# A scan and a mixture of experts in one kernel: experts' slots grouped three batches and one, and rows of C broadcast by TensorE

## The diff under test

The second layer's groups become batches i = 0, 1, 2 (12 tiles, 31 slots) and i = 3 (4 tiles, 15 slots), instead of two times two batches (23 slots each). For i = 2 and 3 the rows of C are no longer stored and reloaded: VectorE splits B and C together into three bf16 parts, TensorE multiplies the row's picking column with them into one of the three banks (cbc), and ScalarE copies the bank to the same buffer. The SCHEDULE is new throughout; its last lines stand here. Three small changes of buffers go with it.

```diff
--- before.py
+++ after.py
@@ -55,7 +55,7 @@
 TAPS = 4
 HID1 = 512
 HC = HID1 // P
-GROUPED = [[0, 1], [2, 3]]
+GROUPED = [[0, 1, 2], [3]]
 NG = len(GROUPED)
 GT = [TB * len(group) for group in GROUPED]
 SLOTS = [n * TOPK + E - 1 for n in GT]
@@ -85,78 +85,77 @@
 
 
 SCHEDULE = """
...
-cload.3.14 decay.3.13 decay.3.14 sum.3.5 drive.3.13 step.3.13 slot_y.42 bcast.3.13 slot_t.45 slot_h.44 cmul.3.11
-drive.3.14 slot_h.45 cmul.3.12 slot_y.43 slot_y.44 slot_y.45 wt.2 bcast.3.14 step.3.14 sum.3.6 sum.3.7 mix.0
-decay.3.15 cload.3.15 gate1.3.1 sum.3.8 sum.3.9 cmul.3.13 drive.3.15 gather.2.0 bcast.3.15 cmul.3.14 sum.3.10
-sum.3.11 mix.1 step.3.15 sum.3.12 sum.3.13 scan_out.3 wt.3 sum.3.14 sum.3.15 wo1.2 wb.2 done.0 done.1 cmul.3.15
-wb.3 wo1.3 mix.2 gather.3.0 done.2 mix.3 done.3
...
+slot_y.36 decay.3.12 sum.3.5 slot_h.37 step.3.9 gather.1.0 cbc.3.12 bcast.3.11 slot_t.39 cmul.3.9 decay.3.13
+slot_y.37 drive.3.10 step.3.10 drive.3.11 step.3.11 slot_h.38 bcast.3.12 slot_h.39 cmul.3.10 drive.3.12 sum.3.6
+step.3.12 cbc.3.13 slot_t.40 slot_y.38 gather.2.0 slot_t.41 slot_y.39 slot_h.40 slot_t.42 decay.3.14 mix.0
+slot_h.41 bcast.3.13 cmul.3.11 sum.3.7 bcast.3.14 slot_t.43 cmul.3.12 slot_y.40 drive.3.13 sum.3.8 mix.1
+cbc.3.14 slot_h.42 done.0 slot_t.44 slot_y.41 decay.3.15 step.3.13 slot_h.43 slot_y.42 bcast.3.15 drive.3.14
+slot_h.44 sum.3.9 step.3.14 cmul.3.13 cmul.3.14 slot_t.45 slot_y.43 drive.3.15 cbc.3.15 slot_h.45 step.3.15
+cmul.3.15 slot_y.44 slot_y.45 gather.3.0 done.1 sum.3.10 wt.3 sum.3.11 wo1.2 sum.3.12 gate1.3.1 wb.3 sum.3.13
+mix.2 done.2 scan_out.3 sum.3.14 mix.3 sum.3.15 wo1.3 done.3
 """
 
 
@@ -175,10 +174,11 @@
     "score": "act", "attn": "dve", "wout": "dve", "sh_out": "act", "pair_in": "dve", "oct": "act",
     "pair_h": "dve", "pair_sum": "dve", "u1": "act", "gate1": "act", "xproj": "act", "dt": "act", "wo1": "dve",
     "rank1": "dve", "count0": "dve", "count1": "dve", "slot_t": "act", "slot_h": "act", "slot_y": "act",
-    "wt": "act", "wb": "act",
+    "wt": "act", "wb": "act", "cbc": "act",
 }
 BANKS = 3
 WARM = 22
+C_BY_PE = {2, 3}
 N_SET, N_MADE = 17, 7
 
 
@@ -209,9 +209,8 @@
         row = sb("row", [P, R_END])
         skip = wb[:, B_W1:B_W2].rearrange("p (h c) -> p h c", h=HV)
         ident = sb("ident", [P, P])
-        w8 = sb("w8", [P, NT, E])
         b2_diag = wb[0:TB * E, B_W13:B_W13 + TB * D]
-        pick_state = sb("pick_state", [3 * 2 * NS, NS], BF16)
+        pick_state = sb("pick_state", [3 * 2 * NS, 2 * NS], BF16)
         upper = sb("upper", [P, P], BF16)
         ones = sb("ones", [P, P], BF16)
         before4 = sb("before4", [P, GROUPS, GROUPS], BF16)
@@ -264,6 +263,7 @@
 
 
         lg = sb("lg", [P, 2, NT, E])
+        w8 = lg[:, 0, :, :]
         sc = sb("sc", [P, NT, E])
         sel_s = sb("sel_s", [P, NT, E])
         red = sb("red", [P, NT])
@@ -285,7 +285,7 @@
         cnt = sb("cnt", [P, E])
         cum = sb("cum", [P, E + 1])
         ge = sb("ge", [P, NT * TOPK, E + 1])
-        bc_mid = ge[0:NS, :, :].rearrange("p n e -> p (n e)").bitcast(BF16)[:, 0:S]
+        bc_mid = ge[0:2 * NS, :, :].rearrange("p n e -> p (n e)").bitcast(BF16)[:, 0:S]
         seg = sb("seg", [P, NT * TOPK, E])
         ab = sb("ab", [P, TOPK, P])
         ntile = sb("ntile", [P, E])
@@ -455,7 +455,7 @@
 
             for item in order:
                 kind, m = item[0], item[-1]
-                if kind == "xproj":
+                if kind == "xproj" and m not in C_BY_PE:
                     wait_emptied(sp, item)
                     sp.dma_start(c_rows[m], bc[NS:2 * NS, :]).then_inc(c_out, 16)
                 elif kind == "cload":
@@ -521,7 +521,7 @@
                         pool.wait_ge(const_made, 4 + j)
                         m = pick_state[2 * NS * j:2 * NS * (j + 1), :]
                         pool.affine_select(out=m, in_=m, compare_op=ALU.not_equal, fill=1.0, base=0,
-                                           pattern=[[-1, NS]], channel_multiplier=1).then_inc(const_made, 1)
+                                           pattern=[[-1, 2 * NS]], channel_multiplier=1).then_inc(const_made, 1)
                     pool.wait_ge(const_made, N_MADE)
                 elif kind == "taps":
                     pool.affine_select(out=missing[:, :], in_=missing[:, :], compare_op=ALU.is_gt, fill=0.0, base=TAPS - 1,
@@ -550,7 +550,10 @@
                     _, i, n = item
                     g = step_no(i, n)
                     pool.wait_ge(state_ready, g + 1)
-                    pool.wait_ge(cs_in[g % N_CS], 16 * (g // N_CS + 1))
+                    if i in C_BY_PE:
+                        wait_emptied(pool, ("cbc", i, n))
+                    else:
+                        pool.wait_ge(cs_in[g % N_CS], 16 * (g // N_CS + 1))
                     c = cs[:, g % N_CS, :].unsqueeze(1).broadcast_to([P, HV, S])
                     pool.tensor_tensor(ring[:, g % N_RING], ring[:, g % N_RING], c, ALU.mult)\
                         .then_inc(prod_ready, 1)
@@ -714,7 +717,7 @@
                     if i:
                         wait_filled(act, ("dt", i - 1, 1))
                         act.wait_ge(bcs_ready, i)
-                        act.wait_ge(c_out, 16 * i)
+                        act.wait_ge(c_out, 16 * sum(1 for k in range(i) if k not in C_BY_PE))
                     act.activation(dtT[:, :], bank(item)[0:RANK, :], ACT.Copy)
                     act.activation(bc[:, :], bank(item)[RANK:RANK + 2 * NS, :], ACT.Copy).then_inc(taken, 1)
                 elif kind == "dt":
@@ -748,6 +751,12 @@
                         ins = act.activation(decay[:, g % N_DA, h, 1:S], delta[:, i % 2, h, 1:S], ACT.Exp,
                                              scale=neg_a[:, h, n:n + 1])
                     ins.then_inc(decay_ready, 1)
+                elif kind == "cbc":
+                    _, i, n = item
+                    g = step_no(i, n)
+                    wait_filled(act, item)
+                    act.wait_ge(prod_ready, g - N_CS + 1)
+                    act.activation(cs[:, g % N_CS, :], bank(item)[:, :], ACT.Copy).then_inc(taken, 1)
                 elif kind == "slot_t":
                     m = item[1]
                     wait_filled(act, item)
@@ -957,6 +966,12 @@
                         pe.wait_ge(drive_ready, g)
                     pe.matmul(p_b[:, :], pick_state[:, n:n + 1].broadcast_to([3 * 2 * NS, P]),
                               bcs[:, i % 2, :], start=True, stop=True).then_inc(b_cast, 1)
+                elif kind == "cbc":
+
+                    _, i, n = item
+                    pe.wait_ge(bcs_ready, i + 1)
+                    pe.matmul(dst[:, :], pick_state[:, NS + n:NS + n + 1].broadcast_to([3 * 2 * NS, P]),
+                              bcs[:, i % 2, :], start=True, stop=True).then_inc(filled, 1)
                 elif kind == "sum":
 
                     _, i, n = item
@@ -1264,6 +1279,7 @@
                     wait_filled(dve, item)
                     sums = bank(item)[0:HID0, 0:E * E].rearrange("p (e g) -> p g e", e=E)
                     if n == 0:
+                        wait_filled(dve, ("attn", LAST, 1))
                         link(dve.memset(htp, 0.0))
                         dve.tensor_copy(htp[:, :, 0:E], sums).then_inc(taken, 1)
                     else:
@@ -1275,8 +1291,9 @@
                     wait_emptied(dve, item)
                     if i >= 2:
                         dve.wait_ge(b_cast, step_no(i - 2, NS - 1) + 1)
-                    parts = [bcs[2 * NS * j:2 * NS * j + NS, i % 2, :] for j in range(3)]
-                    rest, mid = bc[0:NS, :], bc_mid[:, :]
+                    rows_split = 2 * NS if i in C_BY_PE else NS
+                    parts = [bcs[2 * NS * j:2 * NS * j + rows_split, i % 2, :] for j in range(3)]
+                    rest, mid = bc[0:rows_split, :], bc_mid[0:rows_split, :]
                     link(dve.tensor_copy(parts[0], rest))
                     link(dve.tensor_tensor(rest, rest, parts[0], ALU.subtract))
                     link(dve.tensor_copy(mid, rest))
```

More of the change, by code:

```diff
@@ L87 @@
 SCHEDULE = """
[L88 to L151, removed]
-wt.1 decay.3.10 drive.3.11 sum.3.2 decay.3.11 cload.3.10 step.3.11 slot_y.39 drive.3.12 decay.3.12 bcast.3.10
@@ L153 @@
-slot_h.41 wb.1 cmul.3.6 sum.3.3 slot_y.40 gather.1.0 cload.3.11 cmul.3.7 slot_t.43 bcast.3.11 cmul.3.8
-cload.3.12 cmul.3.9 cmul.3.10 step.3.12 slot_y.41 slot_h.42 slot_t.44 bcast.3.12 cload.3.13 slot_h.43 sum.3.4
-cload.3.14 decay.3.13 decay.3.14 sum.3.5 drive.3.13 step.3.13 slot_y.42 bcast.3.13 slot_t.45 slot_h.44 cmul.3.11
-drive.3.14 slot_h.45 cmul.3.12 slot_y.43 slot_y.44 slot_y.45 wt.2 bcast.3.14 step.3.14 sum.3.6 sum.3.7 mix.0
-decay.3.15 cload.3.15 gate1.3.1 sum.3.8 sum.3.9 cmul.3.13 drive.3.15 gather.2.0 bcast.3.15 cmul.3.14 sum.3.10
@@ L158 @@
-sum.3.11 mix.1 step.3.15 sum.3.12 sum.3.13 scan_out.3 wt.3 sum.3.14 sum.3.15 wo1.2 wb.2 done.0 done.1 cmul.3.15
-wb.3 wo1.3 mix.2 gather.3.0 done.2 mix.3 done.3
```

(64 more changed lines are left out.)

## The computation

```python
# second layer, attention part, for each of the 16 states n
h = dA_t * h + dBu_t              # a scan over 512 steps
y = y + h * C_t                   # C_t: one number per state and step, the same for all channels
out = ((y + u * D_skip) * gate) @ Wo + bo
# second layer, experts
h = relu(x @ w1[e] + b1[e]); o = h @ w2[e] + b2[e]    # top 2 of 8 experts, weighted sum
x = x + attn_out * silu(experts_out)
```

## Where the time went without the edit

| | before |
|---|---|
| median of 3 runs | 439.34 us (437.56 to 440.83) |
| profiled execution, its own time | 438.77 us |
| its span | 437.0 us |
| TensorE busy | 380.8 us (87%) |
| VectorE busy | 362.1 us (83%) |
| ScalarE busy | 284.6 us (65%) |
| GpSimd busy | 290.1 us (66%) |
| DMA moved | 59.76 MB |
| cmul (L555), 64 times | 150.4 us, idle before it 36.3 us |
| scan (L1319), 64 times | 146.2 us, idle before it 11.5 us |
| loads of rows of C, 64 times | 256.0 KB each, 3.9 us to landing |

### Its profile

How to read it: one execution, slowest core, us unless ns; L and a number is a source line. 1 busy time by engine, 2 the same in 40 slices (tenths; PEclk the granted TensorE clock), 3 DMA queues, 4 the chain that set the end, 5 groups by cost and what they waited for, 6 DMA issues and landing times.

```text
span 437.0 us, 6149 instructions
## 1 busy us (share of the span) xinstructions
PE 380.8 (87%) x1822; PEld 243.9 (56%) x1822; DVE 362.1 (83%) x461; ACT 284.6 (65%) x582; POOL 290.1 (66%) x200
## 2 busy tenths in 40 slices
PE   7999999797794899999326999999999999999980
PEld 7556436352251456467114878857757768766450
DVE  2756488999989899989999899963898998997656
ACT  1734679998586855846715476649877867873711
POOL 1371001680796585998576876488889899898870
PEclk9999999999988899999758599999999999999995
DMA  7920020000422010221552669858678879993122
GB/s 190 359 85 0 0 101 0 25 1 3 144 70 76 16 56 26 74 83 45 175 184 71 218 188 290 247 150 285 232 218 253 261 225 290 264 279 91 47 68 76
DMA packets 42295, 59.76 MB, mean 137 GB/s; under 512 B 4724, under 2 KB 26484, under 8 KB 42263
## 3 DMA queue, kind: packets, MB, share of 16 engines
q1 hardware_dynamic: 39840, 54.54, 40.7%
q0 software_dynamic: 2048, 4.20, 3.3%
q10 hardware_dynamic: 374, 0.63, 0.6%
HBM read 50.05 MB, written 9.31 MB: 136 GB/s over the span
## 4 chain that ended last, share of the span: by engine, by line
PE 42%; DVE 20%; POOL 16%; issue 12%; DMA 4%; ACT 3%; SPq 1%; DVEq 0%; POOLq 0%; ACTq 0%
DVE ring L1319 9%; PE p_y L977 6%; POOL ring L555 6%; DVE drive L1301 4%; PE work L1029 4%; PE work L1022 4%; PE work L854 4%; POOL ring L562 3%; PE work L930 3%; POOL slot_in L572 3%; PE work L832 3%; DMA slot_out<-region 2%; PE work L846 2%; POOL sq L583 2%; PE work L794 2%
## 5 line engine op out<-in xcount | busy, mean ns | idle before, releaser
L555 POOL TENSOR_TENSOR ring<-ring,cs 128x1024 f32<-128x1024 f32 x64 | 150.4, 2367 | 36.3 <-DVE ring L1319 19.8
L1319 DVE TENSOR_TENSOR_SCAN ring<-decay,drive 128x1024 f32<-128x1024 f32 x64 | 146.2, 2285 | 11.5 <-ACT decay L748 9.3
L1301 DVE TENSOR_TENSOR drive<-du,p_b 128x1024 f32<-128x1024 f32 x64 | 78.5, 1226 | 16.2 <-PE p_b L958 14.7
L748 ACT ACTIVATE decay<-delta,neg_a 128x511 f32<-128x511 f32 x128 | 84.4, 721 | 8.6 <-DVE ring L1319 4.5
L977 PE MATMUL p_y<-ring,ident 128*128 128x512 f32 x160 | 79.6, 628 | 3.0 <-POOL ring L562 2.2
L605 ACT ACT_TABLE_LOAD x40 | 51.3, 1283 | 21.5 <-DVE XN L1379 6.2
L562 POOL TENSOR_TENSOR ring<-ring 128x1024 f32<-128x1024 f32 x24 | 57.3, 2393 | 0.5
L977 PEld LDWEIGHTS p_y<-ring,ident 128*128 128x128 f32 x160 | 30.3, 198 | 36.5 <-issue 29.7
L545 POOL TENSOR_SCALAR rstd<-mv 128x4 f32<-128x4 f32 x8 | 1.8, 229 | 69.0 <-DVE mv L1089 69.0
L572 POOL DMA_INDIRECT slot_in<-XN,pos x32 | 32.4, 1013 | 18.5 <-DVE pos L1368 10.1
L958 PE MATMUL p_b<-bcs,pick_state 96*128 96x512 bf16 x64 | 26.1, 408 | 20.8 <-DVE drive L1301 20.6
(11 more groups left out here) (197 smaller groups left out, 635.8 us busy)
## 6 DMA issues: line engine op xcount, KB each, us to landing
cs<-c_rows SPq DMA_DIRECT2D x64, 256.0 KB, 3.9
region<-experts SPq DMA_DIRECT2D x27, 514.0 KB, 4.7
early<-experts SPq DMA_DIRECT2D x19, 514.0 KB, 4.4
slot_in<-region SPq DMA_DIRECT2D x2, 1472.0 KB, 17.1
region<-slot_in SPq DMA_DIRECT2D x46, 64.0 KB, 3.9
slot_out<-region SPq DMA_DIRECT2D x46, 64.0 KB, 3.5
X<-x SPq DMA_DIRECT2D x4, 256.0 KB, 9.8
out<-X SPq DMA_DIRECT2D x4, 256.0 KB, 2.4
```

Source lines behind the costliest of these rows:

```text
L555: pool.tensor_tensor(ring[:, g % N_RING], ring[:, g % N_RING], c, ALU.mult)\
L748: ins = act.activation(decay[:, g % N_DA, h, 1:S], delta[:, i % 2, h, 1:S], ACT.Exp, scale=neg_a[:, h, n:n + 1])
L1301: dve.tensor_tensor(drive[:, :, :], du[:, i % 2], p_b[:, :].unsqueeze(1).broadcast_to([P, HV, S]), ALU.mult)\
L1319: dve.tensor_tensor_scan(ring[:, g % N_RING].rearrange("p h t -> p (h t)"), decay[:, g % N_DA].rearrange("p h t -> p (h t)"), drive[:, :, ...
```

## Timing with the edit

The kernel now needs 1.1% more time.

The changed kernel took 443.04 us (median of 20 runs, 438.28 to 445.26), the kernel before 437.18 us in the runs beside it (median of 20, 435.59 to 440.83). The ratio is 1.0111, with a 95% interval of 1.0082 to 1.0139: slower by 1.1%, where 430 us was forecast. A ratio here is not the quotient of the two medians, since it leaves out the few executions that are over 1.5% slower than their kernel's fastest; 1.1% is some 5 us, 3.6 to 6.1 us by the interval. The profiled execution of the changed kernel took 441.69 us, its span is 439.9 us. Against the profiled execution before (438.77 us) it is 2.9 us longer, so the traces show a part of the loss.

What follows compares the result with a forecast made beforehand. The prediction took TensorE, VectorE and GpSimd to share the limit from 263 us, and the end to hang on the last slot. It summed 439.3 - 14.5 - 3 + 8 to about 430 us, range 420 to 440.

Steps and rivals of the forecast that it cites:

- 14.5 us as saved: Behind the last slot: one gather left instead of two, no cmul between, end near 422.5 us, some 14.5 us less.
- The forecast's first paragraph: From 263 us on three engines share the limit: of 87 us TensorE is busy 84.31, VectorE 71.09, GpSimd 70.16.
- The charge of 8 us for later slots: While slots and scan run: 32 TensorE broadcasts (7 us), 32 ScalarE copies (20 us, mostly in idle time), bank turns; 8 us charged.
- The other way that the forecast named: Slots: first group starts 10 us later, bank turns and ScalarE add 15; end near 447 us; slower by over 1%: 0.14.
- the long wait of the scan for a decay: VectorE's scan stood 9.0 us for a decay; the new order may shrink this, 3 us counted as gain.
- half of the reads of C would bring nothing: Reads of C: half go, 8 MB, but GpSimd hardly waited for them, so nothing was counted.

## Looking back

### Why the prediction was wrong

**The main cause: there was no idle time at the end for regrouping to recover.** In the kernel before, the gather of the third batch (10 us on GpSimd) stood behind the last slot, with two products behind it, and I counted 14.5 us as saved when that gather moved ahead. But GpSimd stood only 1.45 us for that last slot: it had been working without a gap until then. The 10 us were work, not waiting. In either grouping GpSimd must do three gathers and all products of C ahead of the last gather. Moved forward, the gather pushed the products back: the last product ended at 419.3 us instead of 417.1 us, and the last gather began at 419.51 us instead of 417.31. The most that moving it could give by itself was the 1.45 us.

**That this is the limit was shown by relieving it.** With half of the matmuls of the last 15 slots left out, the changed kernel took 442.42 us instead of 443.04, and GpSimd's last gather began directly behind its products, at 421.84 us, although the last slot had been copied out at 416 us. With one gather of 10 us left out as well it took 435.67 us and the last gather began at 412.07 us. The gather left out alone gave no gain (448.59 us): the freed time turned into 12.9 us of waiting for the scan, which in part waited for TensorE, and one VectorE instruction was held for some 5 us among it. So TensorE is full up to the same moment, and a gain needs both. The ends of the traces say the same: in the changed kernel TensorE's last sums were done at 431.55 us and the last gather's rows had landed at about 431.3 us (an estimate); with the lighter slots the last mix waited for the gather, with the gather left out alone it waited for the sums.

**The step that failed** is "from about 402.5 us, 10 us of gather plus the same 10 us ... ends near 422.5, some 14.5 us less". It kept the last slot at 399.7 us and let the gather and the products fit in ahead of it. The chain of waits showed the gather behind the slot, and I took the order in the chain for a wait; GpSimd's own row, 1.45 us of idle time ahead of that gather, would have told. The forecast's first paragraph named GpSimd among the limiting engines, and the sum then treated it as free.

**The charge of 8 us for later slots was too small.** The last slot's copy moved from 399.4 to 417.3 us, 17.9 us, more than the 14.5 us counted as gain. The sum had only the gather behind the last slot; in the changed kernel TensorE also works on there for 14.3 us, sums of products for the most part, until 431.55 us, and by then it is as late as GpSimd. With the lighter slots that copy moved by only 1.3 us (to 416.0); TensorE stood idle more instead (47.76 us busy between 361 and 417 us, against 54.27). Why the slots moved so far no run isolated. The other way that the forecast named, slots 25 us later and an end near 447 us, was the nearer one, but it too had the last slot alone as the limit.

**What was right:** the long wait of the scan for a decay did go (the scan's idle time fell from 11.5 to 2.1 us), more than the 3 us counted, but the drives' idle time rose from 16.2 to 22.5 us, most of it waiting for TensorE, which took back two thirds. That half of the reads of C would bring nothing agrees with the traces: from 263 us on GpSimd waited 1.3 us for them before and 1.6 us after.

**What stays open:** why it is 1.1% slower (some 5 us) and not equal. The two traces show 2.9 us of it. By then GpSimd had come late into its last, full stretch; the idle time ahead of its scatters rose from 18.5 to 22.8 us and that ahead of its products from 36.3 to 43.1 us, but no run isolated one of these, and idle time ahead of other work fell. The grouping and the new order of all stages were not tested apart. What the broadcasts of C cost is open too: with the rows of C read from HBM again in the new order the kernel took 444.69 us, ratio 1.0105 beside 1.0111, but its products stood 5.7 us for a late load. The opposite test, the old grouping and order with the rows of C broadcast by TensorE, took 466.08 us because products stood 25.2 us for copies that I had placed late, and says nothing on the grouping.

### What to carry to other kernels

Before work is moved out from behind a wait, read how long the engine that does it stood idle there: only that idle time can be won by the move, and the rest is work that pushes back whatever stands after its new place. Then read when the other engines' work behind the same point would be done. When two engines are full up to the same moment, relieving either alone may show nothing; an experiment that relieves both tells this from a wrong theory. In a kernel with one fixed order for all engines a delay on one of them can pass to the others.

### What the runs showed of the hardware

A VectorE operation with two operands in SBUF can be held until a whole run of GpSimd operations has ended, not just the one that is running. In the changed kernel (VectorE's timeline):

```profile
414.95 4.96 DVE L1403 TENSOR_TENSOR XNT<-XNT,sq 128x512 f32<-128x512 f32 x1
419.94 0.69 DVE L1404 TENSOR_TENSOR X<-X,XNT 128x512 f32<-128x512 f32 x1
```

Two operations of the same form take 4.96 and 0.69 us. The first ends at 419.91 us, just after GpSimd's run of five products (407.75 to 419.34 us), the last of which began only at 417.0 us. In four more of the kernels, variants of the changed one, the same operation took 5.47 to 6.71 us, and in all five it ended 0.55 to 0.57 us after that run of products. VectorE's scan, which reads one of its two inputs from PSUM, took its usual 2.29 us within the same run, at 412.75 us. The held operation was off the path that sets the end in the changed kernel. In the kernel without the first gather another operation was held ahead of a scan step (5.90 us instead of 1.14). The Trainium skill's page "SBUF — State Buffer", section "Who interferes with whom", says that a VectorE instruction with two SBUF inputs contends with a GpSimd instruction that reads SBUF, and that the ports which they share are an exclusive lock; the traces agree, and show that the block can last over several GpSimd instructions in a row.
